# Sixteen-expert layer of a decoder: from every expert over every token to rows sorted by expert

### Which function is being tuned?

```python
def _L1_ffn_ref(x, Wr, br, W1, W3, W2, gamma, beta):   # xf: 1024 x 128, e = 16, W1: 128 x 512
    probs = jax.nn.softmax(xf @ Wr + br, axis=-1)
    vals, idx = jax.lax.top_k(probs, 2)
    w = vals / vals.sum(axis=-1, keepdims=True)
    combine = sum over k of w[:, k:k + 1] * one_hot(idx[:, k], e)
    for ei in range(e):
        h = jax.nn.silu(xf @ W1[ei]) * (xf @ W3[ei])
        y = h @ W2[ei]
        mu = y.mean(axis=-1, keepdims=True)
        var = ((y - mu) ** 2).mean(axis=-1, keepdims=True)
        y = (y - mu) * jax.lax.rsqrt(var + EPS) * gamma[ei] + beta[ei]
        out = out + combine[:, ei:ei + 1] * y
    return out
...
x = x + _L1_ffn_ref(_layernorm(x, axis=-1), ...)
```

### What was edited?

Each token is copied to two rows of a table in memory, `rows_in`, one for each of its experts, and the rows of an expert begin at a multiple of 128. That makes at most 31 tiles of 128 rows, each of one expert. VectorE works out the row of each copy (`place`) and the expert of each tile (`expert_of`); GpSimd writes the rows with sixteen indirect transfers. For each tile SyncE reads the expert's number into a register and loads that expert's weights, in two transfers into a ring of three slots. TensorE transposes the tile and computes gate, up and down in f32, with no split in high and low parts; the rows are normalised, scaled by gamma and stored to `rows_out`. Sixteen indirect transfers gather them back, and VectorE adds them to X with their weights. The beta term is added at the start. The loops are written out in full.

```diff
+E1, F1, TOP1 = 16, 512, 2
+SORTED = E1 + TOP1 * TILES - 1
+GROUP, RING = 4, 3
...
-            def load_expert(e, k, first=False):
-                positive_wait(sp, m1_down, 8 * e - 8 if not first else 0)
-                sp.dma_start(ring1[:, k, :, :], dram["stream1"][e]).then_inc(m1_load[k], 16)
...
+                sp.wait_ge(*consts.at("all"))
+                sp.dma_start(rows_in.rearrange("(i p) d -> p i d", p=P),
+                             zero[:, :].unsqueeze(1).to_broadcast([P, SORTED, D])).then_inc(rows_zeroed, 16)
...
+            if moe1:
+                sp.wait_ge(*aside_ready.at(5, "experts"))
+                weights = {}
+                def load_up(i):
+                    e = sp.value_load(expert_of[0:1, i:i + 1], min_val=0, max_val=E1 - 1)
+                    weights[i] = dram["stream1"][bass.ds(e, 1), :, :].rearrange("e p n -> p (e n)")
+                    if i >= RING:
+                        sp.wait_ge(*rows_up.at(i - RING))
+                    sp.dma_start(ring[:, i % RING, 0:2 * F1], weights[i][:, 0:2 * F1]).then_inc(m1_up[i % RING], 16)
+                load_up(0)
+                for i in range(SORTED):
+                    if i + 1 < SORTED:
+                        load_up(i + 1)
+                    if i >= RING:
+                        sp.wait_ge(*rows_down.at(i - RING))
+                        sp.wait_ge(*rows_scaled.at(i - RING))
+                    sp.dma_start(ring[:, i % RING, 2 * F1:], weights[i][:, 2 * F1:]).then_inc(m1_down[i % RING], 16)
+                    if i == RING - 2:
+                        sp.wait_ge(rows_scattered, 16 * TOP1 * TILES)
+                        load_rows(0)
+                        load_rows(1)
+                    if i % GROUP == 0 and 2 <= i // GROUP + 1 <= (SORTED - 1) // GROUP:
+                        load_rows(i // GROUP + 1)
+                    if i % GROUP == 2 and i >= 6:
...
-                    for h in range(2):
-                        for fb in range(4):
-                            gate_up(e, k, h, fb)
-                            if fb >= 2:
-                                down(e, k, h, fb - 2)
-                            elif h:
-                                down(e, k, 0, fb + 2)
-                            elif not first:
-                                down(e - 1, 1 - k, 1, fb + 2)
-                expert(0, 0, True)
-                with pe.Fori(1, E1 // 2) as i:
-                    expert(2 * i - 1, 1)
-                    expert(2 * i, 0)
...
+                def turn_rows(i):
+                    pe.wait_ge(rows_loaded[i // GROUP % 2], 16 * (i // (2 * GROUP) + 1))
+                    if i >= 2:
+                        pe.wait_ge(*rows_xT.at(i - 2))
+                    tr(PAIR[:, 4 + i % 2, 0:P], rows1(i), ident[:, :]).then_inc(*rows_turned.tick(i))
+                def gate_up(i):
+                    pe.wait_ge(*rows_xT.at(i))
+                    pe.wait_ge(m1_up[i % RING], 16 * (i // RING + 1))
+                    for a in range(2):
+                        if i >= 2:
+                            pe.wait_ge(*(rows_hidden if a else rows_silu).at(i - 2))
+                        for fb in range(F1 // P):
+                            w = ring[:, i % RING, a * F1 + fb * P:a * F1 + (fb + 1) * P]
+                            last = mm(PAIR[:, 2 * (i % 2) + a, col(fb)], w, rowsT(i), start=True, stop=True)
+                        last.then_inc(*(rows_up if a else rows_gate).tick(i))
+                def down(i):
+                    pe.wait_ge(m1_down[i % RING], 16 * (i // RING + 1))
+                    pe.wait_ge(*rows_hidden.at(i))
+                    if i >= 2:
+                        pe.wait_ge(*rows_centred.at(i - 2))
+                    for fb in range(F1 // P):
+                        last = mm(BANK[:, i % 2, 0:D], hidden1(i)[:, col(fb)],
+                                  ring[:, i % RING, 2 * F1 + fb * P:2 * F1 + (fb + 1) * P],
+                                  start=fb == 0, stop=fb == F1 // P - 1)
+                    last.then_inc(*rows_down.tick(i))
+                pe.wait_ge(*aside_ready.at(s, "beta"))
+                turn_rows(0)
+                for i in range(SORTED):
+                    gate_up(i)
+                    if i + 1 < SORTED:
...
+                        turn_rows(i + 1)
+                    if i:
+                        down(i - 1)
+                down(SORTED - 1)
                 pairs.readers[:] = [(x_new, (s, 1))] * 3
...
+                def turned(i):
+                    act.wait_ge(*rows_turned.at(i))
+                    act_fn(rowsT(i), PAIR[:, 4 + i % 2, 0:P], ACT.Copy).then_inc(*rows_xT.tick(i))
+                turned(0)
+                for i in range(SORTED):
+                    act.wait_ge(*rows_gate.at(i))
+                    if i >= 2:
+                        act.wait_ge(*rows_hidden.at(i - 2))
+                    act_fn(silu1(i), PAIR[:, 2 * (i % 2), :], ACT.Silu).then_inc(*rows_silu.tick(i))
+                    if i + 1 < SORTED:
+                        turned(i + 1)
...
+                for k in range(TOP1):
+                    last = V.tensor_tensor(eq1[:, k], iota[:, 0:E1].unsqueeze(1).to_broadcast([P, TILES, E1]),
+                                           chosen[:, k, :].unsqueeze(2).to_broadcast([P, TILES, E1]), ALU.is_equal)
+                then(last)
+                V.tensor_tensor(onehot1[:, 0:TILES, :], eq1[:, 0], eq1[:, 1], ALU.add)\
+                    .then_inc(*aside_ready.tick(s, "onehot"))
+                V.tensor_tensor(tq[:, 1, 0:N], tq[:, 2, 0:N], tq[:, 3, 0:N], ALU.add)
...
+                v.wait_ge(*aside_psum.at(s, "cumsum"))
+                total = PAIR[:, 5, N:N + E1]
+                more = tq[:, 0, 2 * N:2 * N + E1 * TILES].rearrange("p (e j) -> p e j", j=TILES)
+                groups, ends, before = tq[:, 1, N:N + E1], tq[:, 1, 2 * N:2 * N + E1], tq[:, 1, 3 * N:3 * N + E1]
+                then(V.tensor_tensor(more, total.unsqueeze(2).to_broadcast([P, E1, TILES]),
+                                     starts.unsqueeze(1).to_broadcast([P, E1, TILES]), ALU.is_gt))
+                then(V.tensor_reduce(groups, more, AX, ALU.add))
+                then(V.tensor_tensor_scan(ends, ones[:, 0:E1], groups, 0.0, ALU.mult, ALU.add))
+                then(V.tensor_tensor(before, ends, groups, ALU.subtract))
+                row = te(tq[:, 2, N:2 * N])
+                then(V.scalar_tensor_tensor(row, before.unsqueeze(1).to_broadcast([P, TILES, E1]), float(P),
+                                            te(PAIR[:, 5, 0:N]), ALU.mult, ALU.add))
+                own = tq[:, 2:4, 2 * N:3 * N].rearrange("p k (t e) -> p k t e", e=E1)
+                for k in range(TOP1):
+                    last = V.tensor_tensor(own[:, k], eq1[:, k], row, ALU.mult)
+                then(last)
+                at = small[:, 0, 16:16 + TOP1 * TILES]
+                for k in range(TOP1):
+                    last = V.tensor_reduce(at[:, k * TILES:(k + 1) * TILES], own[:, k], AX, ALU.add)
+                then(last)
+                then(V.tensor_scalar(at, at, -1.0, None, ALU.add))
+                V.tensor_copy(place[:, :], at).then_inc(*aside_ready.tick(s, "place"))
+                passed = lopart[:, 0, 0, :].rearrange("p (i e) -> p i e", e=E1)
+                then(V.tensor_tensor(passed, iota[:, 0:ROWS].unsqueeze(2).to_broadcast([P, ROWS, E1]),
...
+                def hidden(i):
+                    v.wait_ge(*rows_silu.at(i))
+                    v.wait_ge(*rows_up.at(i))
+                    if i >= 2:
+                        v.wait_ge(*rows_down.at(i - 2))
+                    V.tensor_tensor(hidden1(i), silu1(i), PAIR[:, 2 * (i % 2) + 1, :], ALU.mult)\
+                        .then_inc(*rows_hidden.tick(i))
+                def moments(i):
+                    v.wait_ge(*rows_down.at(i))
+                    then(V.bn_stats(st1[:, i % 2, :], BANK[:, i % 2, 0:D]))
+                    V.bn_aggr(mv1[:, i, :], st1[:, i % 2, :]).then_inc(*rows_mv.tick(i))
+                def normalise(i):
+                    v.wait_ge(*rows_rstd.at(i))
+                    if i >= 4 * GROUP:
+                        v.wait_ge(rows_stored[i // GROUP % 4], 16 * (i // (4 * GROUP)))
+                    V.tensor_scalar(normed1(i), BANK[:, i % 2, 0:D], mv1[:, i, 0:1], rs1[:, i:i + 1],
+                                    ALU.subtract, ALU.mult).then_inc(*rows_centred.tick(i))
+                for i in range(SORTED):
+                    hidden(i)
+                    if i >= 2:
+                        normalise(i - 2)
+                    if i:
+                        moments(i - 1)
+                normalise(SORTED - 2)
+                moments(SORTED - 1)
+                normalise(SORTED - 1)
+                for b in range(B):
+                    v.wait_ge(rows_gathered[b], 16 * TOP1 * TPB)
+                    for k in range(TOP1):
+                        for t in range(TPB * b, TPB * (b + 1)):
```

(197 more changed lines are left out.)

69 lines of the change are left out of this document (16 added, 53 removed).

### Where does the old version spend its time?

One profiled execution on the slowest core, in us unless ns is written; L12 is line 12 of the kernel. 1 busy time (PEld: TensorE's weight loads), 2 busy tenths in 40 slices (PEclk: granted clock), 3 DMA queues, 4 the chain that ended last, 5 costly groups with the idle time before them and its releaser, 6 DMA issues.

```text
span 1492.4 us, 20070 instructions
## 1 busy us (share of the span) xinstructions
PE 1230.2 (82%) x7330; PEld 862.4 (58%) x7330; DVE 697.5 (47%) x1703; ACT 534.1 (36%) x894; POOL 239.5 (16%) x269
## 2 busy tenths in 40 slices
PE   3787499997788897789999999777987877888767
PEld 2454377775455554368888888624546744555333
DVE  5443745545665443444444444356333254345331
ACT  0233122221345453324444444333321144444552
POOL 3300011110000000015555555400000010000000
PEclk9699699999899998999999999998999989998967
DMA  3000011111000000001111111200001100000000
GB/s 111 0 1 1 1 37 37 37 37 52 0 1 1 1 0 1 1 1 47 45 45 45 46 46 46 80 29 0 1 1 35 52 1 0 1 1 1 1 0 14
DMA packets 23375, 31.92 MB, mean 21 GB/s; under 512 B 6335, under 2 KB 18806, under 8 KB 23312
## 3 DMA queue, kind: packets, MB, share of 16 engines
q1 hardware_dynamic: 23312, 31.06, 6.8%
HBM read 30.53 MB, written 0.52 MB: 21 GB/s over the span
## 4 chain that ended last, share of the span: by engine, by line
PE 58%; DVE 18%; ACT 10%; issue 6%; POOL 4%; DMA 4%; ACTq 0%; DVEq 0%; SPq 0%; POOLq 0%
PE PAIR L938 11%; ACT probs L1211 5%; PE PAIR L674 5%; PE BANK L1029 4%; PE BANK L854 4%; PE BANK L970 4%; DMA ring<-in_stream 4%; PE PAIR L827 4%; DVE negmax L1588 3%; PE PAIR L734 2%; PE PAIR L786 2%; ACT spread_k L1211 2%; PE BANK L805 2%; PE PAIR L837 1%; DVE xn L1533 1%
## 5 line engine op out<-in xcount | busy, mean ns | idle before, releaser
L1211 ACT ACTIVATE probs<-PAIR 128x512 f32<-128x512 f32 (+4 forms) x386 | 269.1, 702 | 428.3 <-PE PAIR L963 148.5
L674 PE MATMUL PAIR<-filler 128*128 128x512 bf16 x512 | 179.9, 393 | 31.4 <-ACT probs L1211 25.4
L1588 DVE TENSOR_REDUCE negmax<-PAIR 128x8 f32<-128x616 f32 (+4 forms) x176 | 138.7, 815 | 120.6 <-PE PAIR L796 89.9
L938 PE MATMUL PAIR<-qst 128*128 128x512 f32 x388 | 170.2, 439 | 11.2 <-DVE combB L1989 4.6
L2013 DVE TENSOR_TENSOR probs<-probs,PAIR 128x512 f32<-128x512 f32 x128 | 88.0, 687 | 144.3 <-ACT probs L1211 140.2
L938 PE MATMUL PAIR<-kst,qst 128*128 128x512 f32 x388 | 154.3, 398 | 0.0
L938 PE MATMUL PAIR<-qst,kst 128*128 128x512 f32 x388 | 154.1, 397 | 0.0
L1029 PEld LDWEIGHTS BANK<-ring,probs 128*128 128x128 f32 x1024 | 131.3, 191 | 25.1 <-DVE probs L2013 10.9
L2219 POOL TENSOR_SCALAR vareps<-meanvar 128x4 f32<-128x4 f32 x24 | 5.5, 230 | 866.5 <-DVE meanvar L1525 866.5
L1029 PE MATMUL BANK<-ring,probs 128*128 128x128 f32 x1024 | 137.1, 277 | 7.9 <-ACT probs L1211 7.9
L674 PEld LDWEIGHTS PAIR<-filler 128*128 128x128 bf16 x512 | 50.2, 99 | 114.2 <-issue 35.7
(11 more groups left out here) (308 smaller groups left out, 1988.1 us busy)
## 6 DMA issues: line engine op xcount, KB each, us to landing
ring<-in_stream SPq DMA_DIRECT2D x16, 768.0 KB, 4.2
ring<-in_stream SPq DMA_DIRECT2D x33, 192.0 KB, 2.3
ring<-in_stream SPq DMA_DIRECT2D x8, 512.0 KB, 3.7
w_wk<-in_wk SPq DMA_DIRECT2D x4, 256.0 KB
gammarow<-in_gamma SPq DMA_DIRECT2D x16, 64.0 KB, 3.0
w_wq<-in_wq SPq DMA_DIRECT2D x3, 256.0 KB
X<-in_x SPq DMA_DIRECT2D x1, 512.0 KB, 4.1
out<-X SPq DMA_DIRECT2D x2, 256.0 KB, 2.3
```

What stands on the lines that cost most here:

```text
L674: mm(bank, filler[:, 0:P], filler[:, :], start=True, stop=True, skip_group_check=True)
L938: last = mm(dst, r32(left[i]), r32(right[j]), start=start and n == 0, stop=stop and n == 2, skip_group_check=True)
L1211: return nc.scalar.activation(out, in_, func, bias=bias, scale=scale)
L1588: V.tensor_reduce(dst, src, AX, ALU.max, negate=True).then_inc(*max_read.tick(s, b, *at))
```

### What were the times without the change?

| what | before |
|---|---|
| time, median of 3 runs | 1495.69 us (1494.17 to 1497.16) |
| the profiled execution: time, span | 1494.12 us, 1492.4 us |
| busy in the span: PE, DVE, ACT, POOL | 1230.2, 697.5, 534.1, 239.5 us |
| mean granted clock of TensorE | 0.93 of full speed |
| HBM read, written | 30.53 MB, 0.52 MB |

### Faster or slower?

Change in run time: -9.9%.

The changed kernel took 1348.25 us (median of four runs, 1343.97 to 1352.59) beside 1496.43 us for the kernel before; the ratio is 0.9006, with a 95% interval of 0.8961 to 0.9052. The profiled execution had a span of 1342.2 us, 150.2 us less than before.

A forecast was written before the change was run, and what follows sets the result against it. TensorE was taken to bound the old stage, about 325 us; the new one sums 10 + 27 + 4 + 124 + 10 + 27 = 202 us, 123 us less. Predicted kernel 1373 us, between 1340 and 1425 us.

The forecast's parts named there:

- exposed transfers: Both ends of the stage: 16 indirect scatters and 16 gathers, previously hidden work now in the open, 27 us each.
- Router and places: Start of the stage: router, counts and places exposed, about 10 us, with TensorE on filler.
- the first rows: After the scatter, before the loop: reading the first rows back, 4 us.
- The loop: The 31 tiles: 4.0 us per tile, 124 us, taken between TensorE's and the transfers' bounds.
- TensorE bound of 3.0 us: Per tile in the loop: eight gate/up products, four down products and a transpose at 0.23 us each, 92 us for 31.
- bound of 4.5 us for one transfer at a time: Per tile in the loop: fetching 832 KB of weights, from 768 KB landed in 4.2 us.
- the forecast's lower bound for the transfers: Per tile in the loop: 832 KB of weights at the queue's mean rate, 306 GB/s, taken as 2.7 us.
- The norm and store after the loop: End of the stage: the last tile's norm and store, about 10 us.
- Scatter and gather: Stage's two ends: 16 indirect transfers each, guessed at 1.5 us each on GpSimd plus landing, 27 us per end.
- The additions to X: End of the stage: the additions hide under the gathers and add nothing.
- The way to end slower: Indirect transfers at 4 us each, half-level clock at 7 us per tile: stage 369 us, kernel 1540 us; slower 0.05.

### Why was the prediction right in direction, and where its sizes were off?

**The main cause.** The forecast was that the stage shrinks because TensorE has 31 tiles to do instead of sixteen experts on all tokens, and that exposed transfers give part of it back. That is what was measured. With the kernel before run for only 4 of its 16 experts, and nothing else changed, its stage fell from 324.6 to 95.8 us, 2.38 us for each of the 96 units of one expert and 128 tokens that were left out. With 62 tiles instead of 31 the changed stage grew by 106.5 us, 3.44 us a tile. So the gain is the count of units, 128 to 31; the new tile is the dearer one, and the change gains although its pipeline is slower per unit. Even where nothing waits, TensorE needs 2.79 us for a new tile and 2.27 us for an old unit: the gate and up products take 1.79 us instead of 1.38 us, the down products 0.89 us in both, and a transpose comes on top. The stage lost 154.0 us (324.6 to 170.6), and the whole span 150.2 us.

**What is given back.** The 31 tiles need 74.8 us more than 32 units in the old loop. Their loop is about 30 us longer (106.4 us against 32 x 2.38 = 76 us): some 16 us of it were weights loaded late, as shown below, and 14 us the dearer products and handoffs. Scatter, first rows, norm and store, gather and last additions are 54.3 us in the open. The router in the open adds 9.9 us, and the old loop's own start and drain, 95.8 - 76 = 20 us, goes off against these.

**The forecast's terms.** The total was 1373 us, with 202 us for the stage; it came out at 1348.25 us and 170.6 us, near the lower end of the range (1340 to 1425 us). Router and places were taken at 10 us and took 9.9 us; the first rows at 4 us, and took 3.7 us. Three terms were too large, and one was left out:

- The loop, at 124 us or 4.0 us a tile, took 106.4 us. The 4.0 us were set between a TensorE bound of 3.0 us and a bound of 4.5 us for one transfer at a time. TensorE without waits needed 2.79 us a tile. The transfers overlapped (the two loads of a tile took 4.8 and 4.0 us to land, and a tile 3.43 us), so the second bound did not apply. (By its own numbers, 832 KB at 306 GB/s, the forecast's lower bound for the transfers is 2.8 us and not 2.7 us, which changes nothing.) No wait stood behind the 4.0 us, so that it came within 0.6 us of the tile is in part luck.
- The norm and store after the loop were taken at 10 us, which no row priced, and took 5.4 us.
- Scatter and gather, at 27 us each, took 21.5 and 21.3 us. The guess of 1.5 us for one transfer was high: each follows the last after 1.26 us, plus 2.2 to 2.5 us for the last landing. With half of the indirect transfers the two stretches shrank by 8.3 and 9.9 us and the stage by 16.0 us, its loop having grown by 2.2 us, so they stand exposed, as forecast. The Trainium skill, "DMA: Bandwidth & Descriptors", section "Anatomy of one DMA — SWDGE (gpsimd) path", gives about 2.0 us fixed plus bytes over 436 GB/s for one transfer issued by GpSimd, an estimate of 2.15 us for 64 KB. The last landings of the changed kernel, 2.2 and 2.5 us, are near it; with half of the transfers the scatter's last took 4.0 us, and why was not tried.
- The additions to X were put at nothing, as hidden under the gather; the second half's 2.4 us came after it.

**What sets the tile's 3.43 us.** The forecast looked for it between TensorE's and the transfers' bounds; it was the moment at which SyncE issues the loads. With weights loaded for the first three tiles only, the loop took 89.2 us instead of 106.4 us and TensorE had no gaps, so the gaps were waits for weights. With the same bytes, but with the rows scaled by ones, so that no down load waits for GpSimd to have read gamma from the ring, and with the stores one tile later, the loop took 90.1 us, and the rate rose from 287 GB/s to between 340 and 358 GB/s. The changed kernel thus lost some 16 us to loads issued late behind GpSimd's scale, a term that the forecast did not have. (The move of the stores was not tried apart.)

**The way to end slower.** The forecast named indirect transfers at 4 us each and half a clock in the loop. The transfers cost 1.26 us. The granted clock had been 0.74 of full speed during the scatter and was 0.91 from 682 to 700 us, where the first tile's gate and up products took 3.47 us instead of 2.02 us, but it was 1.00 from 700 to 780 us. During the gather, with TensorE idle, it read 0.50; the rest of the kernel took no longer for it, 520.8 us from the end of this stage against 522.1 us before.

### What carries over to other kernels?

When most of a dense stage's products are for pairs that are not needed, count the units that are left and price one unit in the new form, then add both ends as plain serial time: here 97 units less paid for 54 us of exposed ends and a tile that is 1.4 times as dear. The loop runs all 31 tiles whatever the router chose, although 2048 rows would fill 16; a loop as long as the routing needs was not run. A transfer share of 0.9 is no proof that transfers are at their limit; look at what the issuing engine waits for, and ask whether the last reader of a buffer (here GpSimd, of a row of gamma) can be moved out of it. The 16 us here were shown with ones in gamma's place and later stores; a kernel with gamma in a buffer of its own was not run. A scatter of many indirect transfers lasts as long as their spacing on the issuing engine times their number, here 1.26 us each for 64 KB, and the last landing on top; whether fewer and larger ones are cheaper was not run.

### What was not expected of the hardware?

The transfer engines showed 0.90 busy while moving 287 GB/s, and 0.98 to 1.00 while moving 340 to 358 GB/s with the same transfers: the busy share hardly told of the room that was left. Each load of 512 KB took longer to land (5.3 us instead of 4.8 us), and yet the loop was 16 us shorter.

Stages ahead of the change did not start at the same time. The router's last product ended at 645.7 us in the kernel before, 650.9 us in the changed one, and between 647.2 and 654.5 us in the five kernels of the experiments. Ahead of it the granted clock was lower over the same work. The stretches from one addition to X to the next show it, first the kernel before, then the changed one (stretch, length, busy us of PE, PEld, DVE, ACT, POOL, the granted clock, the share of time the transfer engines were busy, GB/s):

```profile
504.90:579.00 74.10, 64.46 (x472) 39.34 (x471) 32.44 (x59) 35.69 (x54) 1.27 (x2) 1.00 0.00 1
```
```profile
503.50:583.60 80.10, 70.31 (x464) 41.89 (x471) 32.45 (x59) 35.65 (x54) 1.26 (x2) 0.91 0.00 1
```

VectorE and ScalarE were busy equally long in both. The mean clock was 1.00 in one and 0.91, between its two levels of 1.2 and 2.4 GHz, in the other, and the stretch took 6.0 us longer; the rest, to the last addition ahead of the stage, took 59.6 and 60.1 us. Runs of one kernel differ too: with weights loaded for three tiles only, four runs had mean clocks from 0.888 to 0.907 and took from 1338.42 down to 1324.10 us. Why the clock differs was not tried. The changed kernel reaches the stage about 5 us later, as much as a third of an experiment's effect on the whole kernel, which is why the stage's length and not the kernel's time was compared.
